# A decoder layer with experts: the causal selections placed behind the second norm's rows, and the first expert's weights split in sixteen half pieces

## The chip, the cores and the metric

The kernel runs on one core of one Trainium2 chip. The metric is device time per execution in microseconds (us), the median of several runs. One core has five engines that follow their own instruction streams and meet through semaphores: PE (TensorE, matrix products; its weight loads are listed as PEld), DVE (VectorE), ACT (ScalarE), POOL (GpSimd) and SP (SyncE, which only starts transfers here).

## What is computed

32 sequences of 128 tokens and 256 channels go through one decoder layer with three normalised sublayers:

```python
x = _layernorm(x + _L0_attn_ref(x, past_kv, W_qkv, gn_weight, gn_bias))   # retention with a decay mask, group norm
x = _layernorm(x + _L0_xattn_ref(x, ctx, ctx, Wq, Wk, Wv, Wo, bo))        # causal softmax attention, 16 heads of 16
x = _layernorm(x + _L0_ffn_ref(x, router_w, w_fc, b_fc, w_proj, b_proj))  # 8 experts of 1024, best 2 per token
```

In the second line the scores above the diagonal are masked before the softmax. In the third each token goes to the two experts with the largest logits, with weights from a softmax over these two.

## The kernel before

**Two phases.** In the attention phase the 32 sequences go through a software pipeline, one sequence per *step* k: in step k the retention and first norm of sequence k run beside the attention scores of k - 1 and k - 2, the second norm and the routing logits of k - 3, and the routing itself and the sending of rows to the experts of k - 4. `At(k - 3)` in the code is sequence k - 3. After step 31 a hand-written `drain` finishes the last sequences beside the first expert's first rows. In the expert phase the sent rows are read back in slots of 256 rows per expert. Products that must be precise are made from two parts, a high part rounded by ScalarE and a low part, the exact rest.

**What sets the order.** Each engine has a function `step(k)` with its own hand-written order, in two forms: even steps and odd steps. Nothing reorders it; an instruction that waits holds up all that stand behind it on its engine.

**The parts that matter here.** All names and lines are those of the kernel before.

- `ret_decay` (L1354, VectorE): four products of 128x512 at the start of each step. I use the first of them as the step's beginning.
- `x_low` (L1346, VectorE): the low part of a pair's input, written to xc_lo. In an even step it stands right behind the decay products, in an odd step behind the second norm.
- `ln2_stats` (L1422 to L1425, VectorE): sum, mean and variance of the second norm for sequence k - 3, ending with l2var. GpSimd takes the root (`rstd`, l2rstd, L1869). `ln2_norm` (L1433, VectorE) then writes the normalised row x2_row[..][0], and signals x2_done.
- `put` (L1457 to L1462, VectorE): the places of the rows of sequence k - 4 from TensorE's `rank`.
- `att_mask` (L1833, GpSimd): four selections of 128x512 that zero the exponentials att_p above the diagonal, for sequence k - 2. TensorE's `att_values` (L723) waits for all four.
- `xb_`, `gn_rstd`, `shares`, `x1_bo_`, `send` (GpSimd): the other work of a step there. `gn_rstd` ends with grstd (L1851), which `ln1_stats` (L1390, VectorE) reads. `send` issues two indirect transfers (L1883).
- The first expert's weights: SyncE loads w_raw, 4096 columns of 128 partitions, in step 7 (`LEAD - 1`). `split_hi` (ScalarE) copies a piece of 512 columns to the high part, and `first_low` (L1927, GpSimd) subtracts it to get the low part. With `SPLIT` = 20 and `SPLITS` = 1 that is one piece at the end of each of steps 20 to 27. GpSimd reaches its piece after the step's `send`, when VectorE has already begun the next step. So the pieces lie at the start of steps 21 to 28. After the eighth, `raw_split` lets SyncE load the second expert's weights, in step 28.
- Later experts are split in the expert phase by `split_hi` (ScalarE), `last_hi` and `split_lo` (VectorE), which count on the same semaphore raw_hi.

TensorE's wait for the selections stands in `att_values`:

```python
pe.wait_ge(s["att_masked"], 4 * (c.n + 1))
if c.n + 2 < B:
    pe.wait_ge(s["gn_moments"], c.n + 3)
```

## Time and profile before

| | before |
|---|---|
| median of 3 runs | 976.23 us (974.15 to 979.05) |
| the profiled execution | 976.13 us, span 974.3 us |
| PE busy | 926.0 us, 95% of the span |
| VectorE busy | 689.2 us, 71% |
| ScalarE busy | 605.0 us, 62% |
| GpSimd busy | 484.5 us, 50% |

The profile is of one execution; its times count from the start of the span. In the timeline a row gives the start, the duration and the instruction, and in square brackets the idle time of its engine ahead of it with what ended that. Instructions overlap a little on their engine, so a next start can come before the previous end. The attention phase with its drain fills about the first 540 us of the span.

### The profile page before, as it was taken

Reading aid. Unit: us, or ns where it says so; the run is one execution under the profiler, and the core shown is the slowest. Engines: PE = TensorE matmul, PEld = TensorE weight load, DVE = VectorE, ACT = ScalarE, POOL = GpSimd, SP = SyncE. Lnnn points to the kernel's source line nnn. Section 1 sums busy time; section 2 is a strip of 40 time slices with the busy share of each in tenths; the row PEclk is TensorE's granted clock in tenths of the full one; section 3 lists DMA queues with packets and bytes.
Section 4 is the critical chain, followed back from the end, with each engine's and each line's share of the span. In section 5 each row is a group of like instructions: output and inputs, shape, how many; then the busy total and the mean of one; then the engine's idle time right before and its main releaser. Section 6 shows DMA issues by size and latency. Waiting matters only on the chain.

```text
span 974.3 us, 29030 instructions
## 1 busy us (share of the span) xinstructions
PE 926.0 (95%) x10393; PEld 820.8 (84%) x10393; DVE 689.2 (71%) x1979; ACT 605.0 (62%) x1528; POOL 484.5 (50%) x809
## 2 busy tenths in 40 slices
PE   6899999999999999999988999999999999999973
PEld 4788888888888888888777899999999999999873
DVE  3577888888888888988754677575755775575664
ACT  3556656666567666575665577576755765575672
POOL 0246667677667777777744522232222332232644
PEclk9999999999999999999998999999999999999987
DMA  8311151112111111113012443523425352523732
GB/s 283 89 40 57 56 149 42 62 56 67 56 43 49 62 62 56 47 44 126 29 40 45 120 124 64 143 45 54 130 44 140 54 131 43 145 44 51 259 120 87
DMA packets 57509, 81.77 MB, mean 84 GB/s; under 512 B 5872, under 2 KB 45936, under 8 KB 57264
## 3 DMA queue, kind: packets, MB, share of 16 engines
q1 hardware_dynamic: 42032, 59.30, 19.1%
q0 software_dynamic: 13152, 19.21, 10.5%
q10 hardware_dynamic: 2208, 1.73, 0.6%
q8 instruction: 70, 1.15, 0.5%
q14 instruction: 47, 0.39, 0.1%
HBM read 53.94 MB, written 30.77 MB: 87 GB/s over the span
## 4 chain that ended last, share of the span: by engine, by line
PE 69%; DVE 12%; ACT 7%; issue 6%; POOL 4%; DMA 1%; ACTq 0%; DVEq 0%; POOLq 0%; SPq 0%
PE bank L857 15%; PE bank L895 9%; PE bank L544 9%; PE bank L897 5%; PE bank L706 3%; PE bank L680 3%; PE bank L606 3%; PE bank L747 2%; DVE row_max L1359 2%; PE bank L659 2%; PE bank L631 2%; PE bank L723 2%; ACT h_f L1231 2%; PE bank L626 2%; ACT h_parts L1225 1%
## 5 line engine op out<-in xcount | busy, mean ns | idle before, releaser
L857 PE MATMUL bank<-xs_hi,w_both 128*128 128x256 f32 x1152 | 244.4, 289 | 2.2 <-DVE xs_lo L1559 1.7
L1893 POOL DMA_INDIRECT residual_sum<-y_w,meta_i x64 | 105.9, 1655 | 262.2 <-DVE y_w L1634 245.5
L1592 DVE TENSOR_TENSOR h_parts<-h_f,h_parts 128x256 fp32r<-128x256 f32 x272 | 114.7, 425 | 131.3 <-ACT h_f L1231 117.1
L1225 ACT ACTIVATE h_parts<-bank,bfc_s 128x256 fp32r<-128x256 f32 x256 | 124.5, 487 | 133.1 <-PE bank L857 130.4
L857 PEld LDWEIGHTS bank<-xs_hi,w_both 128*128 128x128 f32 x1152 | 193.2, 192 | 10.1 <-issue 3.6
L895 PE MATMUL bank<-w_both,h_parts 128*128 128x512 f32 x480 | 176.5, 397 | 1.2 <-DVE h_parts L1592 1.0
L857 PE MATMUL bank<-xs_lo,w_both 128*128 128x256 f32 x576 | 163.7, 284 | 0.0
L897 PE MATMUL bank<-w_both,h_parts 128*128 128x256 f32 x480 | 135.0, 281 | 0.0
L1231 ACT ACTIVATE h_f<-bank,bfc_s 128x256 f32<-128x256 f32 x256 | 124.1, 485 | 3.9 <-DVE h_parts L1592 3.3
L857 PEld LDWEIGHTS bank<-xs_lo,w_both 128*128 128x128 f32 x576 | 110.8, 192 | 0.0
L895 PEld LDWEIGHTS bank<-w_both,h_parts 128*128 128x128 f32 x480 | 90.4, 188 | 18.1 <-DVE h_parts L1592 3.6
L897 PEld LDWEIGHTS bank<-w_both,h_parts 128*128 128x128 f32 x480 | 90.5, 189 | 0.0
L1833 POOL TENSOR_SCALAR_AFFINE_SELECT att_p<-att_p 128x512 f32<-128x512 f32 x128 | 82.3, 673 | 6.4 <-ACT att_p L1111 6.3
L1359 DVE TENSOR_REDUCE row_max<-bank 128x4 f32<-128x512 f32 x128 | 79.3, 680 | 4.8 <-PE bank L684 4.8
L1354 DVE TENSOR_TENSOR ret_p<-bank,decay 128x512 f32<-128x512 f32 x128 | 79.2, 680 | 2.8 <-PE bank L606 2.8
L1883 POOL DMA_INDIRECT sent_rows<-x_row,pos x64 | 64.2, 1003 | 20.0 <-issue 14.6
L1111 ACT ACTIVATE att_p<-bank 128x512 f32<-128x512 f32 x128 | 66.1, 603 | 10.7 <-PE bank L711 10.7
L706 PE MATMUL bank<-qx_own,kxT 32*128 32x256 f32 x512 | 44.8, 401 | 0.0
L680 PE MATMUL bank<-kxT,qx_own 32*128 32x128 f32 x1024 | 44.7, 287 | 0.0
L544 PE MATMUL bank<-h_parts,wqk_hi 128*128 128x256 f32 x128 | 39.9, 312 | 4.3 <-DVE xc_lo L1346 3.6
L1869 POOL TENSOR_TENSOR l2rstd<-l2var,small 128x1 f32<-128x1 f32 x32 | 18.1, 566 | 48.9 <-DVE l2var L1425 48.2
L1075 ACT ACTIVATE v_ret<-bank 128x256 f32<-128x256 f32 x32 | 12.3, 384 | 47.7 <-PE bank L544 47.7
(212 smaller groups left out, 2322.1 us busy)
## 6 DMA issues: line engine op xcount, KB each, us to landing
rows<-sent_rows SPq DMA_DIRECT2D x36, 258.0 KB
xc_raw<-in_turned SPq DMA_DIRECT2D x32, 256.0 KB, 3.0
w_raw<-in_w_fc SPq DMA_DIRECT2D x8, 1024.0 KB
w_raw<-in_w_proj SPq DMA_DIRECT2D x8, 1024.0 KB
sent_rows<-in_small_c SPq DMA_DIRECT2D x16, 258.0 KB, 4.7
x_t<-in_x SPq DMA_DIRECT2D x32, 128.0 KB, 2.1
residual_sum<-x_row SPq DMA_DIRECT2D x32, 128.0 KB, 1.7
last_in<-residual_sum SPq DMA_DIRECT2D x8, 512.0 KB, 9.9
```

Of the source, the lines that this page charges most:

```text
L544: last = mm(to, left, right, start=(n == 0), stop=(n == len(passes) - 1))
L706: mm(ps_s[r][:, at], kxT[c.n // 2 % 2][tile(r), k, c.n % 2 * T:(c.n % 2 + 1) * T], qx_own[c.r % 2][tile(r), k, :, :].rearrange("p j t -> p ...
L857: last = mm(ps_h(g, j), w[:, at:at + P], v[:, k, :], start=(n == 0), stop=(n == 3 * NCH - 1))
L895: mm(ps_sum[half][:, :], h_hi[j % 4][:, cols], w[:, :, at:at + C], start=(j == 0), stop=False)
L897: last = mm(to, h_lo[j % 4][:, cols], w[:, 0, at:at + C], start=False, stop=(j == HC - 1))
L1225: A(h_hi[j % 4][:, :], ps_h(g, j), ACT.Gelu_apprx_tanh, bias=bias)
L1231: A(h_f[j % 2][:, :], ps_h(g, j), ACT.Gelu_apprx_tanh, bias=bias)\
L1354: V.tensor_tensor(ret_p[:, r, :], ps_s[r][:, :], decay[:, r, :], ALU.mult)\
L1359: V.reduce_max(row_max[:, r, 0:HPT], ps_s[r][:, :].rearrange("p (h s) -> p h s", s=T), AX.X)\
L1592: V.tensor_tensor(h_lo[j % 4][:, :], full[:, :], h_hi[j % 4][:, :].bitcast(f32), ALU.subtract).then_inc(s["h_split"], 1)
L1833: G.affine_select(out=att_p[:, r, :], in_=att_p[:, r, :], pattern=[[0, HPT], [1, T]], base=0, channel_multiplier=-1, compare_op=ALU.is_ge, ...
L1893: G.indirect_dma_start(total, bass.IndirectOffsetOnAxis(meta_i[:, half:half + 1], 0), y_w[:, half, :], None, compute_op=ALU.add)\
```

## The change

The selections of `att_mask` get one more wait ahead of them. A new function `norm_made` on GpSimd waits until VectorE has written the second norm's row of sequence k - 3, and stands between `rstd` and `att_mask` in both forms of the step. In VectorE's even step `ln2_norm` moves ahead of `put`; in the odd step it already stood right behind `ln2_stats`. The drain has no such wait.

The split of the first expert's weights is cut in sixteen pieces of 256 columns, one at the end of each of steps 10 to 25, made by `first_high` and `first_low`, with a semaphore of its own, first_hi. The counts of the later experts on raw_hi start from zero accordingly. SyncE loads the second expert's weights in step 26.

```diff
--- before.py
+++ after.py
@@ -25,8 +25,8 @@
 NEG = -1.0e30
 LEAD = 8
 ROUND = 4
-SPLIT = B - 12
-SPLITS = 1
+SPLIT = LEAD + 2
+FIRSTS = 2 * HC
 START_IDLE = 9
 DRAIN_IDLE = 3
 EARLY = 4
@@ -292,7 +292,7 @@
...
-            tab_chain counts_ready tab_ready raw_split raw_hi w_ready early_padded
+            tab_chain counts_ready tab_ready raw_split raw_hi first_hi w_ready early_padded
...
@@ -450,7 +450,7 @@
                     sp.dma_start(bproj_first[:, :], b_proj[0, :].partition_broadcast(P))\
                         .then_inc(s["consts_expert"], 16)
                     load_weights(0)
-                if k == SPLIT + HC // SPLITS:
+                if k == SPLIT + FIRSTS:
                     sp.wait_ge(s["raw_split"], 1)
                     load_weights(1)
 
@@ -1129,6 +1129,13 @@
                 A(x2_row[c.r][1][:, 0:C], x2_row[c.r][0][:, 0:C], ACT.Copy).then_inc(s["x2_again"], 1)
 
             PIECE = WROW // HC
+            FIRST = WROW // FIRSTS
+
+            def first_high(j):
+                at = slice(j * FIRST, (j + 1) * FIRST)
+                if j == 0:
+                    act.wait_ge(s_wraw, 32)
+                A(w_hi[0][:, at], w_raw[:, at], ACT.Copy).then_inc(s["first_hi"], 1)
 
             def split_hi(e, par, j):
                 at = slice(j * PIECE, (j + 1) * PIECE)
@@ -1198,9 +1205,8 @@
                         run(max_hi_out, At(k - 1))
                 if k == 0:
                     bits_out()
-                if SPLIT <= k < SPLIT + HC // SPLITS:
-                    for j in range(SPLITS):
-                        split_hi(0, 0, SPLITS * (k - SPLIT) + j)
+                if SPLIT <= k < SPLIT + FIRSTS:
+                    first_high(k - SPLIT)
 
             def between():
                 act.wait_ge(s["got_mix"], 32)
@@ -1468,12 +1474,12 @@
 
             def last_hi(e, par):
                 at = slice((HC - 1) * PIECE, HC * PIECE)
-                dve.wait_ge(s["raw_hi"], HC * (e + 1) - 1)
+                dve.wait_ge(s["raw_hi"], HC * e - 1)
                 V.tensor_copy(w_hi[par][:, at], w_raw[:, at]).then_inc(s["raw_hi"], 1)
 
             def split_lo(e, par, j):
                 at = slice(j * PIECE, (j + 1) * PIECE)
-                dve.wait_ge(s["raw_hi"], HC * e + j + 1)
+                dve.wait_ge(s["raw_hi"], HC * (e - 1) + j + 1)
                 last = V.tensor_tensor(w_lo[par][:, at], w_raw[:, at], w_hi[par][:, at].bitcast(f32),
                                        ALU.subtract)
                 last.then_inc(s["w_ready"], 1)
@@ -1488,8 +1494,8 @@
                         run(ret_decay, At(k), r)
                     pair_run(x_low, (k + 2) // 2, 0)
                     run(ln2_stats, At(k - 3))
+                    run(ln2_norm, At(k - 3))
                     run(put, At(k - 4))
-                    run(ln2_norm, At(k - 3))
                     run(gn_moments, At(k))
                     for r in range(NT):
                         run(att_max, At(k - 1), r)
@@ -1834,6 +1840,10 @@
                                     channel_multiplier=-1, compare_op=ALU.is_ge, fill=no_weight)\
                         .then_inc(s["att_masked"], 1)
 
+            def norm_made(c):
+
+                pool.wait_ge(s["x2_done"], c.n + 1)
+
             def xb_(c):
                 pool.wait_ge(s_load[c.r], 16 * (c.g + 1))
                 if not first(c, 1):
@@ -1918,21 +1928,23 @@
                 for g in range(2, EARLY):
                     add(g, 0)
 
-            PIECE = WROW // HC
+            FIRST = WROW // FIRSTS
 
             def first_low(j):
 
-                at = slice(j * PIECE, (j + 1) * PIECE)
-                pool.wait_ge(s["raw_hi"], j + 1)
-                G.tensor_tensor(w_lo[0][:, at], w_raw[:, at], w_hi[0][:, at].bitcast(f32), ALU.subtract)\
-                    .then_inc(s["w_ready"], 1)
-                if j == HC - 1:
+                at = slice(j * FIRST, (j + 1) * FIRST)
+                pool.wait_ge(s["first_hi"], j + 1)
+                last = G.tensor_tensor(w_lo[0][:, at], w_raw[:, at], w_hi[0][:, at].bitcast(f32), ALU.subtract)
+                if j % 2:
+                    last.then_inc(s["w_ready"], 1)
+                if j == FIRSTS - 1:
                     pool.wait_ge(s["w_ready"], HC)
                     pool.sem_inc(s["raw_split"], 1)
 
             def step(k):
                 if k % 2 == 0:
                     run(rstd, At(k - 3), l2rstd[:, :], l2var[:, :], "ln2_var", "ln2_rstd")
+                    run(norm_made, At(k - 3))
                     run(att_mask, At(k - 2))
                     run(xb_, At(k))
                     run(gn_rstd, At(k))
@@ -1945,15 +1957,15 @@
                 else:
                     run(xb_, At(k))
                     run(rstd, At(k - 3), l2rstd[:, :], l2var[:, :], "ln2_var", "ln2_rstd")
+                    run(norm_made, At(k - 3))
                     run(att_mask, At(k - 2))
                     run(gn_rstd, At(k))
                     run(shares, At(k - 4))
                     run(rstd, At(k), l1rstd[:, :], l1var[:, :], "ln1_var", "ln1_rstd")
                     run(x1_bo_, At(k))
                     run(send, At(k - 4))
-                if SPLIT <= k < SPLIT + HC // SPLITS:
-                    for j in range(SPLITS):
-                        first_low(SPLITS * (k - SPLIT) + j)
+                if SPLIT <= k < SPLIT + FIRSTS:
+                    first_low(k - SPLIT)
 
             pool.wait_ge(s["got_gn"], 32)
             pool.wait_ge(s["got_small"], 16)
```

On VectorE, an even step before, from the variance of the second norm to the moments of the group norm (place, filled and pos are `put`; x_row_0 is the norm's row):

```order
L1425 TENSOR_SCALAR l2var<-l2mv 128x1
L1457 TENSOR_TENSOR place<-bank,filled 128x8
L1458 TENSOR_TENSOR filled<-bank,filled 128x8
L1459 TENSOR_TENSOR place<-hot,place 128x16
L1462 TENSOR_REDUCE pos<-place 128x2
L1433 TENSOR_SCALAR x_row_0<-x_pre,l2mv,l2rstd 128x256
L1375 COPY gm<-bank 128x2
```

The same place now:

```order
L1431 TENSOR_SCALAR l2var<-l2mv 128x1
L1439 TENSOR_SCALAR x_row_0<-x_pre,l2mv,l2rstd 128x256
L1463 TENSOR_TENSOR place<-bank,filled 128x8
L1464 TENSOR_TENSOR filled<-bank,filled 128x8
L1465 TENSOR_TENSOR place<-hot,place 128x16
L1468 TENSOR_REDUCE pos<-place 128x2
L1381 COPY gm<-bank 128x2
```

The norm has moved ahead of the four instructions of `put`.

On GpSimd, from the end of an odd step to the selections of the even step behind it, before, in a step without a piece:

```order
L1875 TENSOR_TENSOR x_bo<-x,bo_s 128x256 [waits ln2_chain,x1_done]
L1883 DMA sent_rows<-x_row_0,pos 35840x258 [waits placed,x2_again]
L1883 DMA sent_rows<-x_row_1,pos 35840x258
L1869 TENSOR_TENSOR l2rstd<-l2var,small 128x1 [waits ln2_var]
L1833 AFFINE_SELECT att_p<-att_p 128x512 [waits att_exp] x4
```

The same place now, in one of steps 12 to 26:

```order
L1885 TENSOR_TENSOR x_bo<-x,bo_s 128x256 [waits ln2_chain,x1_done]
L1893 DMA sent_rows<-x_row_0,pos 35840x258 [waits placed,x2_again]
L1893 DMA sent_rows<-x_row_1,pos 35840x258
L1937 TENSOR_TENSOR w_both<-w_raw,w_both 128x256 [waits first_hi]
L1879 TENSOR_TENSOR l2rstd<-l2var,small 128x1 [waits ln2_var]
L1839 AFFINE_SELECT att_p<-att_p 128x512 [waits att_exp,x2_done]
L1839 AFFINE_SELECT att_p<-att_p 128x512 [waits att_exp] x3
L1851 TENSOR_TENSOR xb<-x_t,gnb 128x256 [waits ln1_chain,loaded2]
```

A half piece (w_both) stands ahead of the root, and the first selection waits for x2_done as well. In an odd step the half piece stands ahead of xb, which there comes before the root.

## Rows read from the trace of the kernel before

**Rows 1.** Timeline of DVE: first decay product of steps 11, 19, 21 and 29.

```profile
175.67 0.68 DVE L1354 TENSOR_TENSOR ret_p<-bank,decay 128x512 f32<-128x512 f32 x1
...
293.59 0.68 DVE L1354 TENSOR_TENSOR ret_p<-bank,decay 128x512 f32<-128x512 f32 x1
...
323.05 2.48 DVE L1354 TENSOR_TENSOR ret_p<-bank,decay 128x512 f32<-128x512 f32 x4
...
445.54 0.68 DVE L1354 TENSOR_TENSOR ret_p<-bank,decay 128x512 f32<-128x512 f32 x1
```

**Rows 2.** Timelines of POOL, DVE and PEld in even step 14, no piece.

```profile
221.27 0.96 POOL L1883 DMA_INDIRECT sent_rows<-x_row,pos  x1 [0.30 <-issue]
224.74 0.57 POOL L1869 TENSOR_TENSOR l2rstd<-l2var,small 128x1 f32<-128x1 f32 x1 [2.50 <-DVE l2var L1425]
225.28 2.40 POOL L1833 TENSOR_SCALAR_AFFINE_SELECT att_p<-att_p 128x512 f32<-128x512 f32 x4
...
222.65 0.68 DVE L1346 TENSOR_TENSOR xc_lo<-xc_raw,h_parts 128x512 fp32r<-128x512 f32 x1
...
224.49 0.15 DVE L1425 TENSOR_SCALAR l2var<-l2mv 128x1 f32<-128x1 f32 x1
225.77 0.17 DVE L1457 TENSOR_TENSOR place<-bank,filled 128x8 f32<-128x8 f32 x1 [1.12 <-PE bank L770]
...
228.27 0.27 PEld L723 LDWEIGHTS bank<-att_p,v_att 128*32 128x32 f32 x12 [0.17 <-issue]
```

**Rows 3.** Timelines of POOL, DVE and PEld in even step 22, with a piece.

```profile
341.15 1.28 POOL L1927 TENSOR_TENSOR w_both<-w_raw,w_both 128x512 fp32r<-128x512 f32 x1
...
344.93 2.45 POOL L1833 TENSOR_SCALAR_AFFINE_SELECT att_p<-att_p 128x512 f32<-128x512 f32 x4
...
341.56 1.44 DVE L1346 TENSOR_TENSOR xc_lo<-xc_raw,h_parts 128x512 fp32r<-128x512 f32 x1
...
347.42 0.27 PEld L723 LDWEIGHTS bank<-att_p,v_att 128*32 128x32 f32 x12 [0.29 <-POOL att_p L1833]
```

**Rows 4.** Timelines of POOL, DVE and PEld in odd step 13, no piece.

```profile
208.16 0.74 POOL L1841 TENSOR_TENSOR xb<-x_t,gnb 128x256 f32<-128x256 f32 x1
209.00 0.56 POOL L1869 TENSOR_TENSOR l2rstd<-l2var,small 128x1 f32<-128x1 f32 x1
209.54 2.90 POOL L1833 TENSOR_SCALAR_AFFINE_SELECT att_p<-att_p 128x512 f32<-128x512 f32 x4
...
209.60 0.72 DVE L1433 TENSOR_SCALAR x_row<-x_pre,l2mv,l2rstd 128x256 f32<-128x256 f32 x1 [0.68 <-POOL l2rstd L1869]
210.24 1.11 DVE L1346 TENSOR_TENSOR xc_lo<-xc_raw,h_parts 128x512 fp32r<-128x512 f32 x1
212.30 0.16 DVE L1375 COPY gm<-bank 128x2 f32<-128x2 f32 x1 [0.94 <-PE bank L638]
...
216.35 0.47 DVE L1390 SCALAR_TENSOR_TENSOR x_pre<-y_c,grstd,xb 128x256 f32<-128x256 f32 x1
...
214.16 0.38 PEld L723 LDWEIGHTS bank<-att_p,v_att 128*32 128x32 f32 x16 [0.17 <-issue]
```

**Rows 5.** Timelines of POOL and DVE in odd step 21, with a piece.

```profile
328.56 2.44 POOL L1833 TENSOR_SCALAR_AFFINE_SELECT att_p<-att_p 128x512 f32<-128x512 f32 x4
...
328.61 1.90 DVE L1433 TENSOR_SCALAR x_row<-x_pre,l2mv,l2rstd 128x256 f32<-128x256 f32 x1 [1.77 <-POOL l2rstd L1869]
```

**Rows 6.** Line L1433 over the run: duration in ns, least/median/most.

```profile
L1433 DVE TENSOR_SCALAR x_row<-x_pre,l2mv,l2rstd x32: 412/820/1901, 62.2 to 532.5; 128x256 f32<-128x256 f32 x32
```

**Rows 7.** Timelines of DVE and POOL in step 31.

```profile
479.78 0.56 DVE L1433 TENSOR_SCALAR x_row<-x_pre,l2mv,l2rstd 128x256 f32<-128x256 f32 x1
...
483.78 0.49 DVE L1390 SCALAR_TENSOR_TENSOR x_pre<-y_c,grstd,xb 128x256 f32<-128x256 f32 x1 [0.22 <-POOL grstd L1851]
...
482.37 0.19 POOL L1848 TENSOR_TENSOR gmsq<-gm 128x1 f32<-128x1 f32 x1 [0.35 <-DVE gm L1375]
```

**Rows 8.** Timeline of ACT around the start of step 14.

```profile
219.56 0.38 ACT L1087 ACTIVATE x1T<-bank 128x256 f32<-128x256 f32 x1 [1.08 <-PE bank L650]
```

## The prediction

> **What bounds the kernel now.** I began with the idle time in front of TensorE's weight loads, then compared two stretches of the attention phase by the moments at which VectorE starts a step's four decay products. The eight quiet steps 11 to 18 take 293.59 - 175.67 = 117.92 us, the eight steps 21 to 28, at whose starts GpSimd works off one of the eight weight pieces, take 445.54 - 323.05 = 122.49 us [rows 1]. So the split costs 122.49 - 117.92 = 4.57 us today, and nothing that the change touches lies on the path of the quiet steps: there TensorE runs without a stop, the 0.17 us ahead of L723 being its own issue time [rows 2, 4]. 4.57 us is 0.47% and nearly the whole prize.
>
> Where the loaded steps lose it differs by parity. In an odd step (21) the piece pushes l2rstd back, and the second norm's row, issued 0.05 us after the first selection, takes 1.90 us [rows 5] where alone it takes 0.41 [rows 6]; VectorE is late with everything behind it, and so is TensorE in the end. In an even step (22) the piece holds x_low (L1346): 1.44 us where it takes 0.68 without [rows 2, 3], until 0.57 us after the piece's end (341.15 + 1.28 = 342.43; 341.56 + 1.44 = 343.00). l2rstd and the selections move with it, and TensorE's loads of att_p start 0.04 us after the last selection: 344.93 + 2.45 = 347.38, then 347.42, with 0.29 us of idle put down to GpSimd [rows 3].
>
> **The change, part by part.** *The wait of the selections, even steps.* In quiet step 14 l2rstd ends at 224.74 + 0.57 = 225.31 and the selections run from 225.28 to 227.68 [rows 2]. Afterwards the norm starts 0.04 us behind l2rstd (209.00 + 0.56 to 209.60 [rows 4]), takes its undisturbed 0.41 [rows 6], and GpSimd hears of it about 0.09 us later (l2var's end, 224.64, to l2rstd at 224.74 [rows 2]; I take a little off for rounding). The selections start at 225.31 + 0.54 = 225.85, 0.56 us later than now. The cover: L723 starts at 228.27, and needs their end 0.04 or 0.05 us before, so they may end at 228.22 against 227.68, a slack of 0.54 us [rows 2, 3]. So the wait uses up the slack to within 0.02 us. I charge 0.02 us to the even steps 4, 6, 8, 10 and 28, which have no piece: 0.1 us.
>
> *The norm ahead of `put`, even steps.* `put` waits for TensorE's ranks until 225.77 in any case [rows 2], and the norm will end at 225.31 + 0.45 = 225.76: the move costs nothing, and x2_turn gets its row earlier.
>
> *The wait, odd steps.* The slack is larger: in step 13 the selections end at 209.54 + 2.90 = 212.44 and L723 starts at 214.16 [rows 4], 1.67 us after allowing for the handover. The cost is bounded in the next paragraph together with the piece.
>
> *Sixteen half pieces instead of eight whole ones.* The work is the same 4096 columns. A GpSimd operation on 128x512 takes 1.28 us [rows 3], one on 128x256 0.74 [rows 4]; the half piece is such an operation, so I take 0.74, with half of 1.28, 0.64, as the low end. It stands at the start of steps 11 to 26, behind the send.
> In an odd step it delays xb and l2rstd. xb would run from 208.16 + 0.74 = 208.90 to 209.64, l2rstd to 210.2, the norm from 210.24 to 210.65, the selections from 210.74. x_low is now issued behind an undisturbed norm, 0.1 us ahead of the first selection; if it holds GpSimd as it does now (2.90 us for the four against 2.40 in an even step [rows 2, 4]), they end at 210.74 + 2.90 = 213.64, 0.48 us before they are wanted. x_low ends by 211.3 alone, 211.9 behind one selection, and the next VectorE operation waits for TensorE until 212.30 anyway [rows 4]. grstd needs 1.41 us behind the selections (482.37 to 483.78 [rows 7]), so it is there at 215.1, and VectorE reads it at 216.35 [rows 4]. The odd steps cost nothing: all 0.9 us or so that each loses now comes back.
> In an even step it starts as the send ends (221.27 + 0.96 = 222.23) and ends at 222.97. x_low, alone from 222.65 to 223.33 [rows 2], ends 0.57 us behind it, at 223.54: 0.21 us late. Nothing covers that any more, because the wait has eaten the slack: 0.02 + 0.21 = 0.23 us in each of steps 12, 14, ... 26, eight of them, 8 x 0.23 = 1.84 us. The ends: with 0.64 us per piece x_low is 0.11 late, 8 x 0.13 = 1.0 us; if x_low slips past, 8 x 0.02 = 0.2 us; if TensorE's margin is 0.1 us smaller than read, 2.6 us.
>
> *ScalarE's half pieces.* A 128x256 copy there takes 0.38 us, and the copy behind the place of a piece waits 1.08 us for TensorE [rows 8]: hidden; without that cover it would be 16 x 0.38 = 6 us.
>
> *Weights and DMA queues.* The first expert's weights are issued in step 7, three steps of some 15 us ahead of their first use. The second's are now issued in step 26 instead of 28, behind a wait on the last half piece, which runs at that step's start, before the row store ahead of it on SyncE is released; behind it stand x loads used three steps later. Nothing.
>
> *Step 31.* Here the norm stands behind the first expert's row split and starts only at 479.78. The selections would start at 479.78 + 0.41 + 0.09 = 480.28 and end at 482.68, so gmsq moves from 482.37 by 0.3 us; VectorE's x1_pre already waits for that chain (0.22 us idle [rows 7]), and this is the last sequence, whose row the drain waits for. I charge 0.3 us, between 0 and 0.7 (the whole delay of the selections).
>
> **Sum:** -4.57 + 0.1 + 1.84 + 0.3 = -2.33 us. The profiled execution took 976.13 us, so 973.8; the median of the runs shown is 976.23, the same within 0.1 us, and they lie between 974.15 and 979.05.
>
> **The rivals.** *A, full cover:* x_low is not held in even steps, or TensorE has 0.2 us more there than I read. Then -4.57 + 0.1 + 0.2 + 0.3 = -4.0, 972.2. For it: a piece half as long gives less to collide with. Against it: x_low starts 0.42 us after the piece begins, well inside it.
> *B, the cost is conserved:* sixteen halves delay the steps as much as eight wholes, and the wait gains nothing, leaving 976.1 + 0.1 + 0.3 = 976.5. For it: 16 x 0.74 = 11.8 us on GpSimd against 8 x 1.28 = 10.2. Against it: GpSimd is idle for long parts of a step, and the loss came from collisions, which are not proportional.
> *C, slower:* in odd steps x_low loses to the selections as the norm does now. If it stays behind three of them, it ends at 210.74 + 3 x 0.6 + 0.57 = 213.1, past 212.30, and the step is late as odd steps are now: 4.57 us over four pairs is 1.14 a pair, less about 0.2 for the even step, 0.9 us, in eight steps 7.4 us: 973.8 + 7.4 = 981.2. It decides from two lost selections on (212.5). For it: the norm's 1.90 us spans three [rows 5]. Against it: x_low starts ahead of the first selection, and in step 13 the norm and x_low were each held by one only (0.72, 1.11 [rows 4]).
> The Trainium skill (SBUF — State Buffer, "Who interferes with whom") says that issue order decides who blocks, and that the first has the shared ports for its whole instruction, no longer. By that rule C could not happen, as x_low is issued first, and the forecast would stand; the norm of step 21 speaks against "no longer", since it was held through three selections [rows 5]. So C keeps a small chance.
>
> **How the numbers follow.** Forecast 0.62, A 0.2, B 0.12, C 0.06. The likeliest gives 973.8; its own range with the ends above is 972.2 to 975.0. The range runs from 971.0 (A, and 1.2 us for the spread that the three runs show) to 977.2 (B with 0.7 us of the same); C stays out. About 0.5%, 4.9 us, is what a measurement of this kernel can tell from no change: faster by more needs A and luck, 0.1; slower by more is C, 0.05; within it 0.85.
>
> **What would show it.** Right: odd steps of 11 to 25 as long as quiet ones (the pair of quiet steps is 117.92 / 4 = 29.48 us); the norm at 0.41 us in nearly all steps; even steps 12 to 26 longer than quiet ones by some 0.2 us, with idle ahead of L723 put down to the selections; x_low near 0.9 us there. Wrong: L723's idle at 0.17 everywhere (A), odd steps near 16 us (C), or all sixteen steps long by 0.3 us (B). The forecast breaks if a half piece takes much less than 0.64 us, or if the handover from VectorE to the selections takes much more than 0.1 us, since every further 0.1 us costs 13 even steps 1.3 us.

## The result and the profile after

| | before | after |
|---|---|---|
| median, runs of both beside each other | 976.31 us (20 runs) | 974.18 us (20 runs) |
| least to most | 973.42 to 980.15 | 969.30 to 978.89 |
| ratio, 95% interval | | 0.9970 (0.9958 to 0.9982) |
| the profiled execution, span | 976.13 us, 974.3 us | 974.18 us, 972.3 us |

The forecast was 973.8 us, 0.9976 of the profiled execution of before. The gain is real and small: 0.3%, inside the 0.5% that the prediction called no change. The two medians differ by 2.1 us, and the interval of the ratio stands for a gain of 1.8 to 4.1 us: it holds the 2.33 us of the forecast, and rival A's 4.0 too. Only the steps of the traces, below, tell these apart. A second measurement of the same kernel gave 0.9971 (0.9958 to 0.9983).

The page of after, its head and the busy times (busy us, share of the span, instructions):

```profile
span 972.3 us, 29075 instructions
PE 923.0 (95%) x10393; PEld 820.6 (84%) x10393; DVE 668.5 (69%) x1979; ACT 605.5 (62%) x1536; POOL 482.9 (50%) x817
```

VectorE is busy 20.7 us less than before, TensorE 3.0 us less. VectorE did no less work (1979 instructions in both); its instructions were held up less. I go on as the prediction did, from step start to step start. Line numbers shift by a few: the decay products are now L1360, the norm L1439, x_low L1352, the selections L1839, the piece L1937. The timeline of VectorE, first decay products of steps 11, 13, 14, 15 and 29 (start, duration):

```profile
176.21 0.68 DVE L1360 TENSOR_TENSOR ret_p<-bank,decay 128x512 f32<-128x512 f32 x1
...
205.86 2.48 DVE L1360 TENSOR_TENSOR ret_p<-bank,decay 128x512 f32<-128x512 f32 x4
...
220.97 2.48 DVE L1360 TENSOR_TENSOR ret_p<-bank,decay 128x512 f32<-128x512 f32 x4
...
235.53 2.47 DVE L1360 TENSOR_TENSOR ret_p<-bank,decay 128x512 f32<-128x512 f32 x4
...
442.86 0.68 DVE L1360 TENSOR_TENSOR ret_p<-bank,decay 128x512 f32<-128x512 f32 x1
```

Steps 11 to 28 took 445.54 - 175.67 = 269.87 us before [rows 1] and take 442.86 - 176.21 = 266.65 us now. If all nine pairs of steps were quiet ones of 29.48 us, it would be 265.3: of the 4.57 us that the split cost, 1.3 are left. They sit in the even steps. Steps 13 and 14 together take 235.53 - 205.86 = 29.67 us, 0.19 more than a quiet pair; of that the odd step has 220.97 - 205.86 = 15.11, as long as a quiet one.

Even step 14, with its half piece, in the timelines of GpSimd, VectorE and TensorE's loads (start, duration, instruction, idle time ahead of it and what ended it); it answers to [rows 2] and [rows 3]:

```profile
222.97 0.74 POOL L1937 TENSOR_TENSOR w_both<-w_raw,w_both 128x256 fp32r<-128x256 f32 x1
...
225.66 0.56 POOL L1879 TENSOR_TENSOR l2rstd<-l2var,small 128x1 f32<-128x1 f32 x1 [1.95 <-DVE l2var L1431]
...
226.75 2.40 POOL L1839 TENSOR_SCALAR_AFFINE_SELECT att_p<-att_p 128x512 f32<-128x512 f32 x4 [0.52 <-DVE x_row L1439]
...
223.36 0.91 DVE L1352 TENSOR_TENSOR xc_lo<-xc_raw,h_parts 128x512 fp32r<-128x512 f32 x1
...
226.26 0.41 DVE L1439 TENSOR_SCALAR x_row<-x_pre,l2mv,l2rstd 128x256 f32<-128x256 f32 x1 [0.68 <-POOL l2rstd L1879]
226.59 0.16 DVE L1463 TENSOR_TENSOR place<-bank,filled 128x8 f32<-128x8 f32 x1
...
229.20 0.48 PEld L723 LDWEIGHTS bank<-att_p,v_att 128*32 128x32 f32 x20 [0.39 <-POOL att_p L1839]
```

Read it as a chain. The half piece holds x_low, which ends at 223.36 + 0.91 = 224.27 instead of 224.04, 0.23 us late; l2rstd, the norm and, through the new wait, the selections move with it. They end at 226.75 + 2.40 = 229.15, and L723 starts 0.05 us later after 0.39 us of idle that is put down to them. Its own issue time is 0.17.

Odd step 13, the same three timelines; it answers to [rows 4] and, as a loaded odd step, to [rows 5]:

```profile
208.79 0.74 POOL L1937 TENSOR_TENSOR w_both<-w_raw,w_both 128x256 fp32r<-128x256 f32 x1
209.48 0.73 POOL L1851 TENSOR_TENSOR xb<-x_t,gnb 128x256 f32<-128x256 f32 x1
210.17 0.57 POOL L1879 TENSOR_TENSOR l2rstd<-l2var,small 128x1 f32<-128x1 f32 x1
211.26 2.79 POOL L1839 TENSOR_SCALAR_AFFINE_SELECT att_p<-att_p 128x512 f32<-128x512 f32 x4 [0.52 <-DVE x_row L1439]
...
210.77 0.41 DVE L1439 TENSOR_SCALAR x_row<-x_pre,l2mv,l2rstd 128x256 f32<-128x256 f32 x1 [1.13 <-POOL l2rstd L1879]
211.10 0.68 DVE L1352 TENSOR_TENSOR xc_lo<-xc_raw,h_parts 128x512 fp32r<-128x512 f32 x1
...
213.01 0.16 DVE L1381 COPY gm<-bank 128x2 f32<-128x2 f32 x1 [1.23 <-PE bank L638]
...
214.88 0.38 PEld L723 LDWEIGHTS bank<-att_p,v_att 128*32 128x32 f32 x16 [0.17 <-issue]
```

The norm takes 0.41 us where it took 1.90 in a loaded odd step [rows 5]. The selections end at 214.05, 0.78 us before they are needed; x_low starts 0.16 us ahead of them and holds only the first (2.79 us for the four against 2.40 in step 14). VectorE waits for TensorE again (1.23 us at L1381). Over the run, the norm's line, durations in ns, least, median, most, against 412/820/1901 in [rows 6]:

```profile
L1439 DVE TENSOR_SCALAR x_row<-x_pre,l2mv,l2rstd x32: 406/413/468, 62.6 to 530.0; 128x256 f32<-128x256 f32 x32
```

Step 31 answers to [rows 7]; VectorE's row and GpSimd's:

```profile
481.22 0.48 DVE L1396 SCALAR_TENSOR_TENSOR x_pre<-y_c,grstd,xb 128x256 f32<-128x256 f32 x1 [0.44 <-POOL grstd L1861]
...
479.81 0.19 POOL L1858 TENSOR_TENSOR gmsq<-gm 128x1 f32<-128x1 f32 x1
```

The idle time ahead of x1_pre grew from 0.22 to 0.44 us: the last sequence is that much later. From the start of step 31 to TensorE's last loads of att_p it takes 42.43 us, 42.16 before.

So the two traces differ by -3.22 us in steps 11 to 28, +0.14 in steps 3 to 10, -0.15 in steps 29 and 30, and +0.27 from step 31 on: -2.96 us. The spans differ by 2.0 only. The rest, +0.4 us up to the first step and +0.6 us behind these loads, I put down to the execution: among the kernels below these two stretches went from 18.9 to 22.3 us and from 455.7 to 458.7 us, without any relation to their edits that I can see.

### The profile page after: what moved, and what is told of

It reads as the page before. It is cut to its first block, busy times and chain, and to the rows that moved or that the text cites. A ratio compares the mean times of both kernels' runs of the same rounds, so it can differ in the third digit from the quotient of the medians.

```text
span 972.3 us, 29075 instructions
## 1 busy us (share of the span) xinstructions
PE 923.0 (95%) x10393; PEld 820.6 (84%) x10393; DVE 668.5 (69%) x1979; ACT 605.5 (62%) x1536; POOL 482.9 (50%) x817
## 4 chain that ended last, share of the span: by engine, by line
PE 66%; DVE 10%; issue 9%; POOL 7%; ACT 7%; DMA 1%; ACTq 0%; POOLq 0%; DVEq 0%; SPq 0%
PE bank L857 15%; PE bank L895 9%; PE bank L544 9%; PE bank L897 5%; PE bank L680 3%; PE bank L706 3%; DVE row_max L1365 2%; PE bank L723 2%; PE bank L606 2%; PE bank L747 2%; PE bank L631 2%; POOL att_p L1839 2%; PE bank L659 2%; ACT h_f L1237 2%; POOL sent_rows L1893 2%
## 5 line engine op out<-in xcount | busy, mean ns | idle before, releaser
L1903 POOL DMA_INDIRECT residual_sum<-y_w,meta_i x64 | 102.6, 1603 | 265.1 <-DVE y_w L1640 251.6
L1839 POOL TENSOR_SCALAR_AFFINE_SELECT att_p<-att_p 128x512 f32<-128x512 f32 x128 | 82.3, 675 | 21.7 <-DVE x_row L1439 14.8
L1360 DVE TENSOR_TENSOR ret_p<-bank,decay 128x512 f32<-128x512 f32 x128 | 79.2, 680 | 3.2 <-PE bank L606 3.2
L706 PE MATMUL bank<-qx_own,kxT 32*128 32x256 f32 x512 | 44.2, 401 | 0.0
L680 PEld LDWEIGHTS bank<-kxT,qx_own 32*128 32x128 f32 x1024 | 36.2, 185 | 6.2 <-issue 3.0
```

What stands on the lines that cost most here:

```text
L680: mm(ps_s[r][:, at], qx_own[c.r % 2][tile(r), k, j, :], kxT[c.n // 2 % 2][tile(r), k, c.n % 2 * T:(c.n % 2 + 1) * T], start=(k == 0 and j ...
L1839: G.affine_select(out=att_p[:, r, :], in_=att_p[:, r, :], pattern=[[0, HPT], [1, T]], base=0, channel_multiplier=-1, compare_op=ALU.is_ge, ...
L1903: G.indirect_dma_start(total, bass.IndirectOffsetOnAxis(meta_i[:, half:half + 1], 0), y_w[:, half, :], None, compute_op=ALU.add)\
```

## The experiments

"Steps 11 to 28" is read from each kernel's profiled execution; the ratio is of timed runs, against the kernel before on the same chip. A single trace resolves 0.1 us of a step, the timed runs about 1.5 us of the whole, so the verdicts rest on the steps wherever they can.

| kernel | median (runs) | before beside it | ratio (95%) | steps 11 to 28 |
|---|---|---|---|---|
| before | | | | 269.87 |
| the change | 974.18 (20) | 976.31 | 0.9970 (0.9958 to 0.9982) | 266.65 |
| 1, the wait alone | 976.22 (12) | 977.73 | 0.9990 (0.9976 to 1.0004) | 268.34 |
| 2, half pieces alone | 975.01 (12) | 977.73 | 0.9974 (0.9960 to 0.9988) | 269.66 |
| 3, wait in odd steps only | 973.98 (12) | 977.73 | 0.9961 (0.9944 to 0.9977) | 265.62 |
| 4, uneven pieces | 973.90 (12) | 977.73 | 0.9963 (0.9948 to 0.9978) | 265.40 |
| 5, as 4, no wait in step 31 | 972.60 (10) | 976.93 | 0.9955 (0.9938 to 0.9972) | 265.46 |
| 6, norm first, no wait in even steps | 973.27 (6) | 976.93 | 0.9954 (0.9937 to 0.9971) | 265.28 |
| 7, the change again | 973.73 (12) | 976.93 | 0.9971 (0.9958 to 0.9983) | 266.78 |
| 8, as 6, no wait in step 31 | 970.22 (6) | 977.73 | 0.9931 (0.9913 to 0.9950) | 265.25 |
| 9, no wait, xb behind the selections | 971.25 (6) | 977.73 | 0.9949 (0.9929 to 0.9969) | 265.62 |
| 10, kernel 6 once more | 972.59 (12) | 977.01 | 0.9958 (0.9942 to 0.9975) | 265.28 |
| 11, kernel 8 once more | 971.81 (9) | 977.01 | 0.9947 (0.9929 to 0.9965) | 265.29 |

**1. The wait alone.** The kernel before with the wait in both forms of the step (one is shown) and the norm ahead of `put`; the weights in eight whole pieces as before.

```diff
+            def norm_made(c):
+                pool.wait_ge(s["x2_done"], c.n + 1)
...
                     run(rstd, At(k - 3), l2rstd[:, :], l2var[:, :], "ln2_var", "ln2_rstd")
+                    run(norm_made, At(k - 3))
                     run(att_mask, At(k - 2))
...
+                    run(ln2_norm, At(k - 3))
                     run(put, At(k - 4))
-                    run(ln2_norm, At(k - 3))
```

> The selections' wait and the norm ahead of put alone; the weights stay in eight whole pieces in steps 20 to 27. Theory (slack account): in odd steps 21 to 27 the norm takes 0.41 us and the selections end about 8.85 us into the step, just before TensorE wants them (8.97), so these steps return to about 15.1 us from 16.0; in even steps 22 to 28 the whole piece holds x_low by 0.77 us and the wait has used up the slack, so they grow from 14.6 to about 15.15 us. Over four pairs -1.4 us, with 0.1 and 0.3 us for the other steps about -1.0 us against before. Rival 1 (the wait is the whole gain, the halves only spread the same work): even steps at most 14.8, about -2.1 us like the change. Rival 2 (the wait only costs, the halves are the gain): odd steps stay near 16, total +1 us or more.

The loaded odd steps 21 to 27 came to 15.10 to 15.13 us, quiet length, from 16.0; the loaded even steps 22 to 26 rose from 14.6 to 15.06 to 15.09, step 28 to 15.30. Steps 21 to 28 took 120.98 us against 122.49: 1.5 us gained, 1.4 expected. The timed ratio alone, 0.9976 to 1.0004, does not tell this kernel from before. Even step 22, the three timelines:

```profile
338.74 1.28 POOL L1931 TENSOR_TENSOR w_both<-w_raw,w_both 128x512 fp32r<-128x512 f32 x1
...
343.06 2.39 POOL L1833 TENSOR_SCALAR_AFFINE_SELECT att_p<-att_p 128x512 f32<-128x512 f32 x4 [0.52 <-DVE x_row L1433]
...
339.14 1.44 DVE L1346 TENSOR_TENSOR xc_lo<-xc_raw,h_parts 128x512 fp32r<-128x512 f32 x1
...
345.50 0.59 PEld L723 LDWEIGHTS bank<-att_p,v_att 128*32 128x32 f32 x24 [0.91 <-POOL att_p L1833]
```

x_low is held as in [rows 3], but its 0.76 us of delay now goes through the wait to L723 whole, since the wait has used up the slack of 0.54 us there. The wait moves the loss from odd steps to even ones and takes a third off it (4.57 to 3.06 us over steps 21 to 28); the smaller pieces are what brings the even part down.

**2. Half pieces alone.** The change without the wait, in both forms, and with the norm behind `put` as before.

```diff
-                    run(norm_made, At(k - 3))
                     run(att_mask, At(k - 2))
...
-                    run(ln2_norm, At(k - 3))
                     run(put, At(k - 4))
+                    run(ln2_norm, At(k - 3))
```

> Sixteen half pieces in steps 10 to 25, no wait of the selections, put ahead of the norm as before. Theory (slack account): even steps with a piece at 14.37 us, since the slack of 0.54 us ahead of L723 covers x_low's 0.2; odd steps depend on how long the selections hold the norm: as in step 21 before (1.90 us) x_low ends 7.9 us into the step, 0.7 past the next operation, and the step is about 0.3 us longer, total about -2 us; as in step 13 (0.72 us) nothing is late and the total is about -4.5 us. Rival (the wait is what the gain comes from): odd steps near 16 us, eight of them, total +2 us or more.

A miss in both parities. Odd steps 13 to 25 took 15.60 us, 0.49 above quiet ones, and even steps 12 to 24 took 14.52 against 14.37; step 26, the eighth with a piece, took 14.29. The odd ones first: steps 13 and 11 in the timelines of GpSimd and VectorE.

```profile
180.33 0.73 POOL L1851 TENSOR_TENSOR xb<-x_t,gnb 128x256 f32<-128x256 f32 x1
181.02 0.56 POOL L1879 TENSOR_TENSOR l2rstd<-l2var,small 128x1 f32<-128x1 f32 x1
181.56 2.90 POOL L1839 TENSOR_SCALAR_AFFINE_SELECT att_p<-att_p 128x512 f32<-128x512 f32 x4
...
181.62 0.73 DVE L1439 TENSOR_SCALAR x_row<-x_pre,l2mv,l2rstd 128x256 f32<-128x256 f32 x1 [1.23 <-POOL l2rstd L1879]
...
210.52 0.57 POOL L1879 TENSOR_TENSOR l2rstd<-l2var,small 128x1 f32<-128x1 f32 x1
211.07 2.39 POOL L1839 TENSOR_SCALAR_AFFINE_SELECT att_p<-att_p 128x512 f32<-128x512 f32 x4
...
211.12 2.48 DVE L1439 TENSOR_SCALAR x_row<-x_pre,l2mv,l2rstd 128x256 f32<-128x256 f32 x1 [1.13 <-POOL l2rstd L1879]
213.53 0.68 DVE L1352 TENSOR_TENSOR xc_lo<-xc_raw,h_parts 128x512 fp32r<-128x512 f32 x1
214.13 0.14 DVE L1381 COPY gm<-bank 128x2 f32<-128x2 f32 x1
```

In step 13 the norm is held through all four selections, 2.48 us, longer than the 1.90 of before, and L1381 comes right behind x_low instead of waiting for TensorE. In step 11, with the same instructions in the same order and the norm again 0.05 or 0.06 us behind the first selection, it gets in behind one. Halving the pieces does not remove the collision; the wait does. Alone the wait gave 1.5 us in steps 11 to 28 and the halves 0.2, together they give 3.2. The even steps: with the norm behind `put`, TensorE's turn of the row (x2_turn, L755), which I had left out, waits for it. The waits of TensorE's loads from 176 to 440 us (what was waited for: us in total, times, longest):

```profile
PEld bank L697 <- DVE row_max L1371: 2.8, 7, 0.4
PEld bank L755 <- DVE x_row L1439: 1.8, 7, 0.3
```

Seven odd steps lose it at L697, seven even ones at L755. After the change neither line waits for VectorE there. The even steps that grew are those in which the third operation of `put` (L1465) took 0.67 to 0.69 us in the midst of the selections; in step 26 it took 0.16, the norm began 0.5 us earlier and nothing waited. Run 3 has both kinds. The timed runs of this kernel are 0.26% faster than before, while its profiled execution, with 978.29 us the longest of its twelve runs, gains only 0.2 us in these steps. If the norm got in behind one selection in more steps of other executions, as in step 11, that could close the gap; no trace of another execution was taken, so this is open. The timed runs by themselves do not tell this kernel from the change (0.9974 and 0.9970): what the wait adds to the halves is shown by the traces alone.

**3. The wait in odd steps only.** The two lines below are those of the even form of the step; its norm goes back behind `put`.

```diff
                     run(rstd, At(k - 3), l2rstd[:, :], l2var[:, :], "ln2_var", "ln2_rstd")
-                    run(norm_made, At(k - 3))
                     run(att_mask, At(k - 2))
...
-                    run(ln2_norm, At(k - 3))
                     run(put, At(k - 4))
+                    run(ln2_norm, At(k - 3))
```

> Sixteen half pieces; the selections wait in odd steps alone, and in even steps put stands ahead of the norm as before. Theory (the even steps' 0.2 us come from wait and held x_low together): even steps back at 14.37 us with L723's idle at 0.17, odd steps 15.1, total -4.57 + 0.3 (step 31) = about -4.2 us against before, 1.9 less than the change. Rival (the piece alone costs the even step 0.2 us): even steps stay at 14.56, total about -2.2 us.

Steps 11 to 28 took 265.62 us, 1.03 less than the change; all pieced even steps but two are at quiet length (14.33 to 14.38). In the two (steps 16 and 24, 14.52 us) L755 waits for the norm behind `put`, 0.5 us in total, as in run 2. What sets them apart is the third operation of `put`, here in steps 14 and 16:

```profile
228.50 0.16 DVE L1465 TENSOR_TENSOR place<-hot,place 128x16 f32<-128x16 f32 x1
...
257.98 0.69 DVE L1465 TENSOR_TENSOR place<-hot,place 128x16 f32<-128x16 f32 x1
```

It begins 5.8 us into the step, while the selections run, and holds the norm behind it. Why it is slow in two steps and not in the other six is not shown. The wait in the even steps is a cost, and `put` ahead of the norm another small one, in the steps in which `put` is slow.

**4. Uneven pieces.** The change, with 384 columns at the start of odd steps and 128 at that of even ones, so that in even steps GpSimd is done about when x_low starts. The line is the same in `first_high` and in `first_low`.

```diff
-                at = slice(j * FIRST, (j + 1) * FIRST)
+                at = slice(j * FIRST + j % 2 * FIRST // 2, (j + 1) * FIRST + (1 - j % 2) * FIRST // 2)
```

> The change with uneven pieces: 384 columns at the end of even steps (run at the start of odd steps), 128 at the end of odd steps (run at the start of even steps); the wait as in the change. Theory (the piece costs the even step what it runs past x_low's start): a piece of 128 columns takes about 0.46 us and ends before x_low needs the ports, x_low stays at 0.68 us, even steps at 14.37 to 14.40; in odd steps the piece takes 1.0 us, the selections end about 0.27 us later than in the change, still 0.5 us early, 15.1 us. Total about -4.0 us. Rival 1 (the loss is conserved): the odd steps lose what the even ones gain, total about -2.2. Rival 2 (the handover is the cost, not x_low): even steps stay at 14.56.

Even step 14 again, the three timelines:

```profile
223.00 0.48 POOL L1937 TENSOR_TENSOR w_both<-w_raw,w_both 128x128 fp32r<-128x128 f32 x1
...
226.57 2.40 POOL L1839 TENSOR_SCALAR_AFFINE_SELECT att_p<-att_p 128x512 f32<-128x512 f32 x4 [0.52 <-DVE x_row L1439]
...
223.41 0.68 DVE L1352 TENSOR_TENSOR xc_lo<-xc_raw,h_parts 128x512 fp32r<-128x512 f32 x1
...
229.02 0.38 PEld L723 LDWEIGHTS bank<-att_p,v_att 128*32 128x32 f32 x16 [0.18 <-POOL att_p L1839]
```

The short piece ends at 223.48, x_low takes its 0.68 us, and L723 waits 0.18, its own issue time. Even steps are at 14.32 to 14.37, odd ones, with pieces of 1.0 us, at 15.11 to 15.18. This takes the 0.19 us per even step from the other side: the wait stays, x_low's delay goes, and the loss goes with it. So the loss needs both, as the prediction had put it.

**6 and 10. The norm ahead of `put`, no wait in even steps.** The change less one line, in the even form.

```diff
                     run(rstd, At(k - 3), l2rstd[:, :], l2var[:, :], "ln2_var", "ln2_rstd")
-                    run(norm_made, At(k - 3))
                     run(att_mask, At(k - 2))
```

> The change with the wait left out in even steps, the norm still ahead of put there. Theory (issue order against the selections matters): the norm is now issued just behind the first selection of the even step, and is held by one or more of the four; held by all four (2.5 us) it ends about 7.8 us into the step, put follows a microsecond later, past the group norm's moments (7.6), and even steps grow to 14.6 or 15 us, quiet ones included; held by one, it ends by 5.9 and even steps are at 14.37. Rival (the wait in even steps is pure cost): even steps all at 14.37, total about -4.2 us.

> Half pieces, the norm ahead of put, the selections' wait in odd steps with step 31 among them: the same kernel as in the earlier run without the wait in even steps, now beside its twin without the wait in step 31. Theory (step 31's wait costs about 0.3 us): within 0.5 us of the twin, about -4.2 us against before. Rival (step 31's wait changes how TensorE's clock falls in the drain): the clock falls to half near 488 us here and not in the twin, and the twin is about 2 us faster.

Both traces: 265.28 us in steps 11 to 28, the floor of nine quiet pairs. Even step 14 of run 6, the three timelines:

```profile
225.65 2.44 POOL L1839 TENSOR_SCALAR_AFFINE_SELECT att_p<-att_p 128x512 f32<-128x512 f32 x4
...
225.71 0.72 DVE L1439 TENSOR_SCALAR x_row<-x_pre,l2mv,l2rstd 128x256 f32<-128x256 f32 x1 [0.68 <-POOL l2rstd L1879]
...
228.39 0.70 PEld L723 LDWEIGHTS bank<-att_p,v_att 128*32 128x32 f32 x28 [0.17 <-issue]
```

The norm collides with one selection and takes 0.72 instead of 0.41 us; nobody waits for those 0.3 us, L723 does not wait at all, and step 30 is at 14.36 us. In even steps the collision that the wait prevents is cheaper than the wait.

**7. The change again, in a second measurement.**

> The change itself, unaltered, on the same chip as the two runs beside it: about -2.5 to -3 us against before, the stretch of steps 11 to 28 at 266.65 us (265.3 plus 7 or 8 times 0.19), step lengths of even steps 12 to 26 at 14.56 us. If its steps differ by more than 0.05 us from the first trace, what the step lengths say of the other runs does not hold.

Even steps 14.55 or 14.56 us, steps 11 to 28 266.78, all within 0.05 us per step of the first trace. So two executions of one kernel agree in the stretch that the comparisons use.

**5, 8 and 11. No wait in step 31.** Kernel 4 and kernel 6, each with one more line:

```diff
             def norm_made(c):
-                pool.wait_ge(s["x2_done"], c.n + 1)
+                if c.n + 4 < B:
+                    pool.wait_ge(s["x2_done"], c.n + 1)
```

> The uneven pieces (384 and 128 columns) with the selections' wait left out in step 31. Theory: the attention steps as in the run with uneven pieces (steps 11 to 28 about 265.4 us, the quiet level being 9 x 29.48 = 265.3), and the stretch from the start of step 31 to TensorE's last loads of att_p back from 42.4 or 42.5 us to the 42.2 of before; about 0.3 us less than with the wait, -4.5 us against before. Rival (the norm held by the selections in step 31 costs as much as the wait): the stretch stays at 42.4 or more.

> Half pieces, the norm ahead of put, the selections' wait in odd steps alone and not in step 31. Theory: steps 11 to 28 at the quiet level of 265.3 us as in the run with the wait in odd steps and the norm ahead of put; step 31's wait costs 0.3 us, so the stretch from step 31's start to TensorE's last loads of att_p is 42.2 us as in the kernel before and in the run of the halves alone (42.2 in both), where the clock falls once there as in those; about -4.5 us against before. Rival (step 31's wait costs nothing, the 42.4 to 42.5 us come from elsewhere): the stretch stays at 42.4 or more.

> The twin without the wait in step 31. Theory: about 0.3 us less than the run beside it, -4.5 us against before, the stretch from step 31's start to TensorE's last loads of att_p 42.2 us if the clock falls near 488 us and 40.7 if it does not, which is chance. Rival: the clock does not fall there again, 40.7 us, and the run is about 2 us faster than the one beside it.

In run 5 the stretch from step 31 to the last loads of att_p took 40.67 us, some 1.8 less than in the kernels with the wait, and run 8 had 40.70. Both looked like a gain of step 31 far beyond the 0.3 us charged. Runs 10 and 11 went on one chip to separate the wait from the other suspect, TensorE's clock: 40.90 with the wait, 42.23 without. The windows from 488 to 492 us of run 10 and then run 11 (busy us and instructions of PE, PEld, DVE, ACT, POOL; then the granted clock):

```profile
488.00:492.00 4.00, 4.00 (x42) 3.22 (x41) 2.69 (x15) 3.28 (x8) 0.82 (x2) 1.00 0.00 0
```

```profile
488.00:492.00 4.00, 4.00 (x28) 2.41 (x27) 1.69 (x9) 1.70 (x3) 0.57 (x1) 0.57 0.00 0
```

In run 11 the granted clock is at the lower level, 1.2 GHz, for most of this stretch (a mean of 0.57); in run 10 it stays at 2.4. The same sixteen loads of L706:

```profile
489.58 0.74 PEld L706 LDWEIGHTS bank<-qx_own,kxT 32*128 32x128 f32 x16 [0.33 <-issue]
```

```profile
489.49 1.37 PEld L706 LDWEIGHTS bank<-qx_own,kxT 32*128 32x128 f32 x16 [0.65 <-issue]
```

Run 6 is the same kernel as 10 and had the fall (0.57 in this window, 42.54 us); run 8 is the same as 11 and had none. So the fall is not the edit's. The two runs of a pair were on different chips, but 10 and 11 shared a chip and so did 5, without the fall, and 6, with it: the chip does not decide it either. Compared like with like, the wait in step 31 costs 40.90 - 40.70 = 0.20 us without the fall. With it the stretch took 42.28 to 42.55 us in six runs with the wait (after, 1, 3, 4, 6 and 7) against 42.16 to 42.23 in three without it and with the old order on GpSimd (before, 2 and 11): 0.05 to 0.4 us from run to run, 0.27 between the means, near what the prediction charged. Run 9 below has no wait either and took 42.45 us: there xb stands between the selections and gmsq, and VectorE's x1_pre waits for the same chain, nearly as long as in after:

```profile
480.08 0.48 DVE L1396 SCALAR_TENSOR_TENSOR x_pre<-y_c,grstd,xb 128x256 f32<-128x256 f32 x1 [0.41 <-POOL grstd L1861]
```

Kernel 8 (and 11) has the lowest ratio: it is faster than before in both measurements (0.9931 and 0.9947). It was not run beside the change, and in the second measurement the intervals of the two overlap; its lead over the change is shown by the steps. These account for some 4.7 us against before (4.6 in steps 11 to 28, 0.15 in 29 and 30); what run 8 shows beyond that came, in its profiled execution, from a short start-up (18.86 us) and the clock, and isn't shown to be its own.

**9. No wait at all, xb behind the selections.** Run 2 left open why the norm is held by one selection in some steps and by three or four in others. In odd steps GpSimd here idles for VectorE's variance before l2rstd, instead of coming from xb. The change without the wait in both forms, and in the odd form:

```diff
-                    run(xb_, At(k))
                     run(rstd, At(k - 3), l2rstd[:, :], l2var[:, :], "ln2_var", "ln2_rstd")
-                    run(norm_made, At(k - 3))
                     run(att_mask, At(k - 2))
+                    run(xb_, At(k))
```

> Half pieces, the norm ahead of put, no wait at all; in odd steps GpSimd's xb stands behind the selections, as it does in even steps. Theory 1 (the norm is held by one selection where GpSimd idled before l2rstd, by three or four where l2rstd followed another instruction without a gap): the half piece ends at 3.7 us and l2rstd waits for l2var until 3.86, the norm takes 0.72 us in every step, steps 11 to 28 take 265.3 us, -4.2 to -4.5 us against before without any wait. Theory 2 (a piece ahead makes the selections hold the norm, gap or not): the norm takes 1.9 to 2.5 us in odd steps 11 to 25 as in the run of the halves alone, these steps 15.5 to 15.6 us, total -1 us or less.

Odd step 13 in the timelines of GpSimd and VectorE, and the norm's line over the run (ns, least, median, most):

```profile
209.41 0.56 POOL L1879 TENSOR_TENSOR l2rstd<-l2var,small 128x1 f32<-128x1 f32 x1
209.96 2.89 POOL L1839 TENSOR_SCALAR_AFFINE_SELECT att_p<-att_p 128x512 f32<-128x512 f32 x4
...
210.01 0.72 DVE L1439 TENSOR_SCALAR x_row<-x_pre,l2mv,l2rstd 128x256 f32<-128x256 f32 x1 [0.68 <-POOL l2rstd L1879]
```

```profile
L1439 DVE TENSOR_SCALAR x_row<-x_pre,l2mv,l2rstd x32: 412/720/794, 62.2 to 528.2; 128x256 f32<-128x256 f32 x32
```

No norm of the 32 is held by more than one selection, with the same 0.05 us between the first selection and the norm as in run 2. Steps 11 to 28 take 265.62 us without any wait: odd steps 15.20 to 15.23, 0.1 longer, even ones 14.29 to 14.30, 0.07 shorter than quiet ones of before. Ahead of that, step 5 took 15.57 us against 15.20 before, and steps 3 to 10 together 0.4 us more. So the wait is one way to keep the norm from the long holds, and this order is another. This is as far as the runs go. The long holds (1.90 us four times before, 2.48 seven times in run 2) all stand in steps where l2rstd followed xb without a gap on GpSimd; but step 11 of run 2, shown above, and step 5 of both kernels have no gap either and were held by one only. A gap was always enough, its absence not always harmful, and what decides there stays open.

## Why the prediction held, point by point

**The prize and its place: right.** The split cost 4.57 us, and TensorE ran without a stop in quiet steps. Run 6 gets back 4.6 us and stands at the floor.

**Odd steps cost nothing: right.** They are at 15.08 to 15.12 us. The norm takes 0.41 us; the selections take 2.79 us (2.90 was taken from a step where the norm was in it too) and end 0.78 us early, 0.48 forecast.

**Even steps pay for the wait and x_low: right, a little too dear.** Forecast was 0.23 us in eight steps, 1.84 us; measured 0.19, 1.5 us. x_low is 0.23 us late (0.21 forecast), and the handover from the norm to the selections 0.08 us (0.09). The term that was off is the slack at L723: I had the wait overdraw it by 0.02 us, while the unpieced even steps 8, 10 and 28, at 14.36 to 14.38, did not lengthen at all, and 0.23 us of lateness cost 0.19, so some 0.04 us were left over. The 0.1 us charged to five unpieced even steps was therefore wrong as to its place; the 0.14 us that steps 3 to 10 do take longer are mostly in odd step 5 (15.33 against 15.20).

**The norm ahead of `put`: not nothing but a gain.** The prediction saw that x2_turn gets its row earlier and gave it no price. Step 30 shows it: 14.51 before, 14.51 and 14.52 in runs 2 and 3, which keep `put` first, 14.38, 14.38 and 14.36 after and in runs 1 and 6. In run 2 it is 0.15 us in seven of the eight pieced even steps, in run 3 in two: those in which `put`'s third operation is slow beside the selections and the norm queues behind it. In the change that operation is still slow (0.54 us in step 14), but the norm stands ahead of it. I had priced that move by who waits for `put`, and should also have looked for who waits for the norm.

**Step 31: right.** 0.3 us charged, 0.27 in the trace, and 0.05 to 0.4 between single runs with and without the wait; the idle time ahead of x1_pre grew by 0.22.

**The rest: nothing, as said.** No new wait for the weights or ScalarE's half pieces shows among TensorE's waits in these steps.

**The sum.** -4.57 + 0.1 + 1.84 + 0.3 = -2.33 forecast; the trace has -3.22 + 0.14 - 0.15 + 0.27 = -2.96 and the timed ratio 0.997 of 976.3 is -2.9 us. The difference of 0.6 us is the cheaper even steps (8 x 0.04 = 0.3), odd steps with a piece that are on average 0.02 us shorter than quiet ones (0.2), and the gain in step 30 (0.15). The forecast of 973.8 us and the median of 974.18 lie closer than that: the small gains that the prediction left out and the executions' spread ahead of and behind the steps, 1.0 us the other way in the profiled one, happened to offset each other. That part of the agreement is luck; the steps are what bears the mechanism out.

**The rivals.** A (full cover) is refuted: L723 waits for the selections in pieced even steps; it is what kernel 4 does, with the shorter piece. B (the cost is conserved) is refuted by 266.65 against 269.87. C (x_low loses to the selections in odd steps) did not happen: x_low took 0.68 us, ahead of them. But its mechanism is real. In run 2 it is the norm that stays out through four selections, 2.48 us. The Trainium skill (SBUF — State Buffer, "Who interferes with whom") has the later of two blocked for the whole instruction of the first. With x_low behind a piece, this case agrees: it ends 0.56 us behind the piece in step 14 of after. With the norm, step 11 of run 2 agrees (0.73 us, one selection) and step 13 differs: 2.48 us is four selections of 0.6 us, not one, and the measurement decides.

## What to carry to other kernels

A wait that keeps two colliding instructions apart is worth it only where the collision lies on the path: here, with half pieces, it freed 0.5 us in an odd step (15.60 to 15.11) and cost 0.19 us in an even one, where the collision was hidden anyway, so price it in each form of the loop apart, by the slack at the instruction that waits last. Where a moved piece of work collides with a partner, a size that ends before the partner starts, or a place where the engine idles, can be worth more than order (runs 4 and 9). And when an instruction is moved ahead of another, look for readers of both.

## What I had not expected of the hardware

The norm stayed out through four back-to-back selections (2.48 us) with the same 0.05 us between the two that elsewhere cost it one (0.72 us).

TensorE's granted clock fell to the 1.2 GHz level near 490 us in some executions of a kernel and not in others (runs 6 and 10, 11 and 8). From 12 to 16 us after the start of step 31, ahead of it, TensorE was busy 1.86 us both in run 10, where the clock did not fall, and in run 6, where it did, and 1.80 us both in run 8 and in run 11: nothing in these windows tells the executions apart. It is worth 1.5 us here (42.23 - 40.70), half of what the change gains, and a single trace of each kernel would have put it down to the edit.

The time to the first step varied by 3.4 us (18.9 to 22.3) between kernels that don't differ there, and step 2 took 15.7 us in runs 3 and 5 instead of 14.4, so a gain of 2 us has to be read from the steps that the change touches.
